# Softmax row multiplies of the last two batches on ScalarE, weights halved over two DMA queues, and a new order at both ends

### Which function is being tuned?

```python
def attn(x, Wr, Wf, Wc, Wo, ln_scale):
    r, f, c = silu(x @ Wr), sigmoid(x @ Wf), silu(x @ Wc)
    combine = lambda a, b: (a[0] * b[0], b[0] * a[1] + (1.0 - b[0]) * b[1])
    _, h = associative_scan(combine, (f, c), axis=1)
    return r * rmsnorm(h, ln_scale) @ Wo

def xattn(input1, input2, ...):
    theta_x = einsum("ld,bdt->btl", theta_w, input2) + theta_b
    phi_x = einsum("ld,bdt->blt", phi_w, input1) + phi_b[:, None]
    p = softmax(einsum("btl,bls->bts", theta_x, phi_x), axis=-1)
    g_x = einsum("ld,bdt->btl", g_w, input1) + g_b
    t_x = einsum("bts,bsl->blt", p, g_x)
    h = relu((t_x - mu) * rsqrt(var + EPS) * ln_gamma + ln_beta)   # mu, var over axes 1 and 2
    return einsum("ol,blt->bot", out_w, h) + out_b[None, :, None] + input2

def ffn(x, weight, bias, gamma, beta):
    return einsum("bsi,oi->bso", layernorm(x, gamma, beta), ternary_quantize(weight)) + bias

x = x + attn(layernorm(x), ...)
x = x + xattn(layernorm(x), ctx, ...)
x = x + ffn(x, ...)
```

### What does the change do?

In the last two batches (m0 and m1) the multiply of the softmax rows by the inverse sums is done by ScalarE in place of VectorE; in all other batches it stays on VectorE. The gate weights f and r are loaded in two halves, one behind x on each of the two DMA queues (SyncE's and ScalarE's), and of c each queue loads a half; a wait for f or r now needs both halves. ScalarE's `load_table` stands at its start. The start and tail lists of every engine have a new order; no call but the eight `scale_prob` changes its engine. The diff, cut to its core (the lists of GpSimd, and the rest of those of the other engines, are reordered in the same manner; indentation is cut by four):

```diff
             load_first_x()
-            load_weight(prob[:, :, :], rows(wf), w_here[F])
-            load_weight(res[:, :, :], rows(wr), w_here[R])
+            load_weight(prob[:, 0:2, :], rows(wf)[:, 0:2, :], w_here[F])
             load_weight(cx[:, :, :], rows(wc)[:, 0:2, :], w_here[C][0])
-            load_weight(fin[:, :, :], rows(wc)[:, 2:4, :], w_here[C][1])
+            load_columns()
+            load_weight(res[:, 0:2, :], rows(wr)[:, 0:2, :], w_here[R])
             load_ffn()
             load_projection(0)
+            load_projection(1)
             load_x(1)
-            load_projection(1)
-            load_out_w()
-            load_columns()
             load_projection(2)
             load_wo()
+            load_out_w()
+            first_ctx()
             load_wide()
-            first_ctx()
             first_res(0)
             first_res(1)
...
+        rows = lambda w: w.rearrange("(k p) n -> p k n", p=P)
+
+        def load_weight(dst, src, done):
+            act.dma_start(dst, src).then_inc(done, 16)
...
-            act.wait_ge(w_here[C][k // 2] if m == C else w_here[m], 16)
+            act.wait_ge(w_here[C][k // 2] if m == C else w_here[m], 16 if m == C else 32)
...
+        def scale_prob(u, n, k):
+            m = u.at(n)
+            act.wait_ge(u.rinv_done, m * KT + (k + 1) + u.before.rinv_done)
+            act.activation(u.prob[:, k, :], u.prob[:, k, :], ACT.Copy, scale=u.rinv[:, k:k + 1])\
+               .then_inc(u.prob_done, 1)
...
             load_half_x()
+            load_weight(prob[:, 2:4, :], rows(wf)[:, 2:4, :], w_here[F])
+            load_table()
+            load_weight(fin[:, :, :], rows(wc)[:, 2:4, :], w_here[C][1])
+            load_weight(res[:, 2:4, :], rows(wr)[:, 2:4, :], w_here[R])
+            w_high(F, 0, prob[:, 0, :])
             norm_x(0, 0)
-            w_high(F, 0, prob[:, 0, :])
             norm_x(0, 1)
             w_high(F, 1, prob[:, 1, :])
             w_high(F, 2, prob[:, 2, :])
             w_high(F, 3, prob[:, 3, :])
...
+            theta_high(SB, m0)
             phi_high(SB, m0)
-            theta_high(SB, m0)
+            gt_copy(SB, m0, 0)
             norm_f(SA, m1, 1, 0)
-            gt_copy(SB, m0, 0)
-            fx_high(SA, m1, 1, 0)
             norm_f(SA, m1, 1, 1)
             g_high(SB, m0)
+            fx_high(SA, m1, 1, 0)
+            exp(SB, m0, 0)
             fx_high(SA, m1, 1, 1)
-            exp(SB, m0, 0)
+            exp(SB, m0, 1)
+            scale_prob(SB, m0, 0)
+            scale_prob(SB, m0, 1)
+            exp(SB, m0, 2)
+            exp(SB, m0, 3)
+            scale_prob(SB, m0, 2)
+            scale_prob(SB, m0, 3)
+            gt_copy(SA, m1, 1)
+            pt_high(SB, m0, 0)
+            pt_high(SB, m0, 1)
+            phi_high(SA, m1)
+            g_high(SA, m1)
+            pt_high(SB, m0, 2)
+            pt_high(SB, m0, 3)
             theta_high(SA, m1)
-            exp(SB, m0, 1)
-            phi_high(SA, m1)
-            exp(SB, m0, 2)
-            gt_copy(SA, m1, 1)
-            exp(SB, m0, 3)
             exp(SA, m1, 0)
-            g_high(SA, m1)
-            pt_high(SB, m0, 0)
+            scale_prob(SA, m1, 0)
             exp(SA, m1, 1)
-            pt_high(SB, m0, 1)
-            pt_high(SB, m0, 2)
+            relu_high(SB, m0)
+            scale_prob(SA, m1, 1)
             exp(SA, m1, 2)
-            pt_high(SB, m0, 3)
             exp(SA, m1, 3)
+            scale_prob(SA, m1, 2)
+            scale_prob(SA, m1, 3)
             pt_high(SA, m1, 0)
             pt_high(SA, m1, 1)
             pt_high(SA, m1, 2)
             pt_high(SA, m1, 3)
-            relu_high(SB, m0)
             centre_c(SB, m0, 0, 0)
-            relu_high(SA, m1)
             centre_c(SB, m0, 0, 1)
             z_high(SB, m0, 0)
             z_high(SB, m0, 1)
+            z_high(SB, m0, 2)
+            z_high(SB, m0, 3)
+            relu_high(SA, m1)
             square_c(SB, m0, 0, 0)
             square_c(SB, m0, 0, 1)
-            z_high(SB, m0, 2)
-            z_high(SB, m0, 3)
             centre_c(SA, m1, 1, 0)
+            centre_c(SA, m1, 1, 1)
...
+            turn_g(SB, m0, 0)
             score_high(SB, m0, 0, 0)
             score_low(SB, m0, 0)
-            turn_g(SB, m0, 0)
+            score_high(SB, m0, 0, 1)
+            score_low(SB, m0, 1)
+            score_high(SB, m0, 0, 2)
+            score_high(SB, m0, 0, 3)
+            score_low(SB, m0, 2)
+            score_low(SB, m0, 3)
+            theta_low(SA, m1, 0)
+            g_high(SA, m1, 1, 0)
             phi_high(SA, m1, 1, 0)
-            score_high(SB, m0, 0, 1)
-            theta_low(SA, m1, 1)
-            score_low(SB, m0, 1)
             phi_high(SA, m1, 1, 1)
-            score_high(SB, m0, 0, 2)
-            phi_low(SA, m1, 0)
-            score_low(SB, m0, 2)
-            phi_low(SA, m1, 1)
-            score_high(SB, m0, 0, 3)
-            score_low(SB, m0, 3)
-            g_high(SA, m1, 1, 0)
             g_high(SA, m1, 1, 1)
             g_low(SA, m1, 0)
+            theta_low(SA, m1, 1)
+            phi_low(SA, m1, 0)
             g_low(SA, m1, 1)
-            score_high(SA, m1, 1, 0)
-            score_low(SA, m1, 0)
-            score_high(SA, m1, 1, 1)
-            turn_g(SA, m1, 1)
-            score_low(SA, m1, 1)
-            score_high(SA, m1, 1, 2)
+            phi_low(SA, m1, 1)
             turn_prob(SB, m0, 0)
             turn_prob(SB, m0, 1)
-            score_low(SA, m1, 2)
             attend_high(SB, m0, 0)
-            score_high(SA, m1, 1, 3)
+            turn_g(SA, m1, 1)
             turn_prob(SB, m0, 2)
-            score_low(SA, m1, 3)
+            turn_prob(SB, m0, 3)
             attend_high(SB, m0, 1)
-            turn_prob(SB, m0, 3)
             attend_low(SB, m0, 0)
             attend_high(SB, m0, 2)
             attend_low(SB, m0, 1)
             attend_high(SB, m0, 3)
             attend_low(SB, m0, 2)
             attend_low(SB, m0, 3)
+            score_high(SA, m1, 1, 0)
+            score_low(SA, m1, 0)
+            score_high(SA, m1, 1, 1)
+            mean_over(SB, m0)
+            score_low(SA, m1, 1)
+            score_high(SA, m1, 1, 2)
+            second_over(SB, m0)
+            score_low(SA, m1, 2)
+            score_high(SA, m1, 1, 3)
+            score_low(SA, m1, 3)
+            attn_out_high(SB, m0, 0)
+            attn_out_high(SB, m0, 1)
+            attn_out_low(SB, m0, 0)
+            attn_out_low(SB, m0, 1)
             turn_prob(SA, m1, 0)
             turn_prob(SA, m1, 1)
             turn_prob(SA, m1, 2)
-            mean_over(SB, m0)
+            turn_prob(SA, m1, 3)
             attend_high(SA, m1, 0)
-            turn_prob(SA, m1, 3)
-            second_over(SB, m0)
             attend_high(SA, m1, 1)
             attend_low(SA, m1, 0)
             attend_high(SA, m1, 2)
...
             attend_high(SA, m1, 3)
             attend_low(SA, m1, 2)
             attend_low(SA, m1, 3)
+            turn_z_half(SB, m0, 0)
             mean_over(SA, m1)
-            attn_out_high(SB, m0, 0)
-            attn_out_low(SB, m0, 0)
             second_over(SA, m1)
-            attn_out_high(SB, m0, 1)
-            attn_out_low(SB, m0, 1)
+            turn_z_half(SB, m0, 1)
+            feed_high(SB, m0, 0)
+            feed_high(SB, m0, 1)
             attn_out_high(SA, m1, 0)
-            turn_z_half(SB, m0, 0)
             attn_out_low(SA, m1, 0)
             attn_out_high(SA, m1, 1)
             attn_out_low(SA, m1, 1)
-            feed_high(SB, m0, 0)
-            turn_z_half(SB, m0, 1)
-            feed_high(SB, m0, 1)
             feed_low(SB, m0, 0)
+            feed_low(SB, m0, 1)
             turn_z(SA, m1, 0)
             turn_z(SA, m1, 1)
-            feed_low(SB, m0, 1)
             feed_high(SA, m1, 0)
...
+            theta_low(SB, m0)
             phi_low(SB, m0)
-            theta_low(SB, m0)
             row_max(SB, m0, 0)
-            fx_low(SA, m1, 1, 0)
             g_low(SB, m0)
             row_max(SB, m0, 1)
-            fx_low(SA, m1, 1, 1)
-            theta_low(SA, m1)
+            fx_low(SA, m1, 1, 0)
             row_norm(SB, m0, 0)
             row_norm(SB, m0, 1)
             row_max(SB, m0, 2)
-            scale_prob(SB, m0, 0)
-            phi_low(SA, m1)
             row_max(SB, m0, 3)
             row_norm(SB, m0, 2)
-            scale_prob(SB, m0, 1)
-            row_max(SA, m1, 0)
+            fx_low(SA, m1, 1, 1)
             row_norm(SB, m0, 3)
-            scale_prob(SB, m0, 2)
-            scale_prob(SB, m0, 3)
-            row_max(SA, m1, 1)
-            row_norm(SA, m1, 0)
+            pt_low(SB, m0, 0)
+            pt_low(SB, m0, 1)
+            phi_low(SA, m1)
             g_low(SA, m1)
-            pt_low(SB, m0, 0)
-            row_max(SA, m1, 2)
-            pt_low(SB, m0, 1)
-            scale_prob(SA, m1, 0)
-            row_max(SA, m1, 3)
             pt_low(SB, m0, 2)
-            row_norm(SA, m1, 1)
             pt_low(SB, m0, 3)
```

(153 more changed lines are left out.)

345 lines of the change are left out of this document (168 added, 177 removed).

### What did one profiled run look like?

How to read it: one execution, slowest core, us unless ns; L and a number is a source line. 1 busy time by engine, 2 the same in 40 slices (tenths; PEclk the granted TensorE clock), 3 DMA queues, 4 the chain that set the end, 5 groups by cost and what they waited for, 6 DMA issues and landing times.

```text
span 734.3 us, 10755 instructions
## 1 busy us (share of the span) xinstructions
PE 700.6 (95%) x3298; PEld 554.1 (75%) x3298; DVE 614.3 (84%) x1383; ACT 450.4 (61%) x908; POOL 375.4 (51%) x518
## 2 busy tenths in 40 slices
PE   2999999999999999999999999999999999988986
PEld 2777777787777877788777877778777888666765
DVE  5988699987899688995999868996889958888794
ACT  4664667448666576556674586655855666446854
POOL 1255456544754546544475437545475444755503
PEclk9999999999999999999999999999999999999998
DMA  7710302131101402014020321114020110402002
GB/s 252 199 51 30 87 0 58 36 97 41 56 3 58 116 1 58 1 58 115 1 58 17 100 58 31 28 58 116 0 58 1 57 58 1 113 3 60 27 1 57
DMA packets 15928, 40.80 MB, mean 56 GB/s; under 512 B 4224, under 2 KB 4736, under 8 KB 15872
## 3 DMA queue, kind: packets, MB, share of 16 engines
q1 hardware_dynamic: 15712, 39.60, 19.2%
q10 hardware_dynamic: 160, 0.52, 0.3%
HBM read 31.73 MB, written 8.39 MB: 55 GB/s over the span
## 4 chain that ended last, share of the span: by engine, by line
PE 79%; DVE 12%; issue 4%; ACT 3%; POOL 1%; DMA 1%; DVEq 0%; SPq 0%; POOLq 0%; ACTq 0%
PE z L1389 11%; PE z L1395 10%; PE z L1392 10%; PE work L1627 4%; PE work L1618 4%; PE work L1547 3%; PE work L1414 3%; PE work L1420 3%; PE work L1415 3%; DVE cs L2198 2%; PE work L1529 2%; PE work L1438 2%; PE work L1553 2%; PE work L1439 2%; PE work L1554 2%
## 5 line engine op out<-in xcount | busy, mean ns | idle before, releaser
L566 POOL TENSOR_TENSOR per_row<-per_row,minus_half 128x2 f32<-128x2 f32 (+1 forms) x47 | 43.7, 933 | 91.3 <-DVE per_row L2251 53.0
L630 POOL TENSOR_TENSOR fs<-fs 128x512 f32<-128x512 f32 x24 | 33.9, 1412 | 59.5 <-ACT fs L913 59.2
L1389 PE MATMUL z<-xt_hi,wr_hi 128*128 128x512 f32 x128 | 54.6, 427 | 0.4 <-DVE r L2165 0.4
L1389 PE MATMUL z<-xt_hi,wf_hi 128*128 128x512 f32 x128 | 52.5, 410 | 0.0
L586 POOL TENSOR_TENSOR tt<-fs,cs 128x256 f32<-128x256 f32 x32 | 29.7, 931 | 42.3 <-DVE pt_lo L2259 21.1
L1392 PE MATMUL z<-xt_hi,wr_lo 128*128 128x512 f32 x128 | 51.3, 401 | 0.0
L1389 PE MATMUL z<-xt_hi,wc_hi 128*128 128x512 f32 x128 | 51.3, 401 | 0.0
L1395 PE MATMUL z<-xt_lo,wf_hi 128*128 128x512 f32 x128 | 51.2, 400 | 0.0
L1395 PE MATMUL z<-xt_lo,wr_hi 128*128 128x512 f32 x128 | 50.9, 398 | 0.0
L1392 PE MATMUL z<-xt_hi,wf_lo 128*128 128x512 f32 x128 | 50.7, 396 | 0.0
L1392 PE MATMUL z<-xt_hi,wc_lo 128*128 128x512 f32 x128 | 50.6, 396 | 0.0
(11 more groups left out here) (301 smaller groups left out, 2283.7 us busy)
## 6 DMA issues: line engine op xcount, KB each, us to landing
res<-in_x_dram SPq DMA_DIRECT2D x32, 256.0 KB, 4.0
cx<-in_ctx_dram SPq DMA_DIRECT2D x30, 256.0 KB, 3.7
out_dram<-fin SPq DMA_DIRECT2D x30, 256.0 KB, 4.0
x_in<-in_x_dram SPq DMA_DIRECT2D x14, 512.0 KB, 7.3
prob<-in_L_attn_Wf_dram SPq DMA_DIRECT2D x1, 1024.0 KB, 7.9
res<-in_L_attn_Wr_dram SPq DMA_DIRECT2D x1, 1024.0 KB, 9.8
prob<-in_L_ffn_weight_dram SPq DMA_DIRECT2D x1, 1024.0 KB, 4.9
res<-in_L_attn_Wo_dram SPq DMA_DIRECT2D x1, 1024.0 KB, 6.5
```

Source lines behind the costliest of these rows:

```text
L566: pool.tensor_tensor(out_ap, in_ap, minus_half[:, 0:width], ALU.pow).then_inc(done, 1)
L1389: pe.matmul(bank[:, :], w_hi[m][:, k, cut], xt_hi[:, k, :], start=(k == 0), stop=False)
```

### What were the times without the change?

| what | before |
|---|---|
| median of 3 runs | 737.54 us (737.28 to 737.61) |
| profiled execution | 736.42 us, of which the span shown is 734.3 us |
| granted TensorE clock, mean | 0.995 |
| TensorE busy | 700.6 us (95%) |
| VectorE busy | 614.3 us (84%) |
| ScalarE busy | 450.4 us (61%) |
| GpSimd busy | 375.4 us (51%) |
| chain that ended last | TensorE 79%, VectorE 12%, issue 4%, ScalarE 3%, GpSimd 1%, DMA 1% |
| TensorE's first wait (for normalised x) | 13.3 us |
| TensorE's waits from there to 90 us | 0.4, 0.2 and 0.2 us |

### Faster or slower?

New time over old: 1.0078, so slower.

The changed kernel takes 742.96 us (median of 6 executions, 740.38 to 745.72) against 737.41 us (736.32 to 737.81, also 6): 1.0078 times as long, 95% interval 1.0062 to 1.0094. The forecast was 734.0 us, 729.5 to 738.3.

A forecast was written before the change was run, and what follows sets the result against it. TensorE, busy for 95% of the span, was taken to bound most of the kernel, leaving gains only at the two ends. Sum: 0.5 + 1.0 + 2.0 = 3.5 us off 737.54, about 734.0 us, range 729.5 to 738.3.

The forecast's parts named there:

- Step on the stage of the last gates: Stage of the last full pair: 4.1 us stand open, but the order removes no VectorE work; 1.0 us of gain counted.
- Step on the last two batches: Last two batches: eight row multiplies to ScalarE take 3.0 us off full VectorE; 2.0 us of gain counted.
- Step on the head: Start: weight copy (0.52 us) ahead of both x tiles starts TensorE about 0.5 us earlier, if the weight has landed.
- booked as slack: Head: the halved weights and the rest of the head's order only fill slack, counted as 0.
- The way to the other side: Last two batches: m1's late softmax and layer norm leave TensorE idle, 3 us more idleness, about 740 us; no own chance.

### Why was the prediction wrong?

**The main cause.** The changed kernel is slower, 742.96 us against 737.41, mainly because of the new order in the second half of the stage of the last gates: n1's statistics, the last four gate products, the scan's last products and the mixing products (gated state times Wo). With the whole of that stage put back the kernel took 737.7 us, with its second half alone 739.0 us, with its first half alone 742.2 us; the fastest executions say the same, 740.4 us for the changed kernel, 736.3 for the one before, 736.0 with the whole stage put back and 736.0 with its second half. In the traces the stage takes 113.6 us where it took 110.9, and mixing begins 95.2 us after the last transposes of x in place of 92.3. Before, the four last gate products stood behind n1's statistics and filled the time in which VectorE, GpSimd and ScalarE make n1's layer norm and relu. The change does three of them earlier, and TensorE stands still for 3.3 us. This wait delays nothing by itself: the output product behind it starts 89.0 us after the transposes, and before it started 90.3 us after them. The loss comes behind it. From there to the first mixing product TensorE needs 6.2 us in place of 2.1: the fourth gate product stands among the output products, most of these run where the clock is low (0.63 us for a matmul in place of 0.40), VectorE takes the third tile of gate r out of its PSUM bank only behind n1's last residual, which waits for them, at 667.6 us, and the first mixing product waits the last 1.5 us for that.

That the loss is in this half is shown; how it divides between the steps is not. With the gate products alone put back the kernel took 739.1 us, but its stage was hardly shorter in the trace (113.5 us), since the wait only moved: 0.4 us for the relu, 2.2 for r. With the eviction put back as well mixing began on time, after 91.9 us, but the low clock then fell on the mixing products, the stage took 113.1 us and the kernel 740.0 us. The gains of single edits also add up to more than the loss of 5.6 us (5.2 for this stage, 2.4 for the order of the small loads alone), which stays open.

**Step on the stage of the last gates: 1.0 us of gain forecast, 2.7 us of loss in the trace, about 5 in the medians.** The prediction saw TensorE idle for 4.1 us there and booked 1.0 us of it as gain, its only reason for not booking more being that the new order removes no work of VectorE. That a new order can also lose stood at nothing, without a reason. It never asked which filler stood in front of which wait, nor what VectorE has to do before the next product may start. The diff answers the first: in TensorE's list `gates(i, 44, 4)` behind the second statistics product becomes one product ahead of the statistics, two between them and one in the middle of the output products. The idleness from 650 to 670 us rose from 4.1 to 6.9 us. In VectorE's list the eviction of r's third tile moves from behind its second to behind n1's last residual. This is the step that failed first and most.

**Step on the last two batches: 3.0 us less of VectorE, 2.0 us of it kept; measured, 0.7 us of loss in the trace.** The reading that VectorE was full (9.92 us of 10) was right, and it was relieved, by 3.8 us and not 3.0, since the 0.38 us counted for a multiply is only what stood of it in the chain. The term that fell is that this frees the end: a multiply takes 0.72 to 0.73 us on ScalarE and 0.48 on VectorE, and it stays in the chain from exponential to transpose, now behind the exponentials on the same engine. Moved alone in the old order, the eight multiplies made the kernel 2.4 us slower, 739.65 us against 737.27. The new order of these lists takes that back: where the clock stayed at 1.00 until 730 us the last two batches took 45.6 us with the whole of the new lists, and 46.2 before, with 10 us of these at a clock of 0.83. So at best 0.6 us were to be had, not 2.0, and where the clock fell with the new lists too, as in the changed kernel, 46.9 us. With the old lists of these batches, and the multiplies back on VectorE, the changed kernel took 741.1 us, within the noise of 743.0. The Trainium skill, page "VectorE: DVE Perf Modes", section "What auto-detection actually checks", says that VectorE takes a mode of two elements at a time when a single source and the destination are in SBUF, with outer dimensions that are even or equal. The traces agree in direction, at less than double the rate: this one-source multiply takes 0.48 us, a multiply of two tensors of the same shape 0.69.

**Step on the head (the start, with the weight's copy ahead of both tiles of x): 0.5 us of gain forecast; 0.1 us measured at the start, which has turned into a loss of 0.9 us by the time of the last pair's transposes.** The condition that the prediction named, that the weight has landed, was just not met: its half on one of the two queues landed 8.7 us after its issue, at 11.0 us, so that ScalarE, which now must copy it first, began with it only 0.07 us before the time at which it had begun with x, and TensorE started at 13.20 us in place of 13.27. In traces of other kernels with this head TensorE started at 13.0 to 14.0 us; in the three with the old head it was always 13.3. Worse is what stood nowhere in the prediction, the order of SyncE's loads, which was booked as slack: the loads of small vectors stand ahead of the ternary product's weight, and in one traced execution, of 742.3 us, of the kernel with the second half of the later stage put back, this weight took 10.3 us to land, against 4.9 to 5.2 us in all traces with the old head, and the last transposes stood 6 us late. With these loads put back the changed kernel took 740.6 us, and none of five executions more than 741.2. That is most of the way from its fastest execution, 740.4 us, to its median, 743.0. The Trainium skill, page "DMA: Bandwidth & Descriptors", section "Issuing engines are not separate DMA queues", says that transfers of all engines share the same 16 DMA engines, and that issuing from several saves only the issuing time. The traces agree: in one piece behind x the weight landed 7.8 to 7.9 us after its issue, and in halves on two queues the later half 8.6 to 9.7 us after.

**The way to the other side.** The prediction gave about 740 us for it, by m1's scores standing behind m0's attention. The result is 3 us above that, and for another reason: with the stage ahead put back, and those scores where the change puts them, the kernel took 737.7 us.

**Range and chances.** The time lies 4.7 us above the range. The range took the three steps' idle time as something that the change could only fill, so that all its losses had to come from one named rival.

### What carries over to other kernels?

Idle time of the bounding engine beside a new order is no gain by itself: for each wait name the filler that stands in front of it, before and after, and then what the other engines must do before the next product may start. Here filling one wait only moved the idleness to the next one, for a PSUM bank whose eviction stood late in VectorE's list. Moving an operation off a full engine helps only if it leaves the chain; compare its duration on both engines, and ask whose queue it then stands in. And read the order of loads at the start as a critical list: small transfers ahead of a large one, or a first copy that waits for a weight, show up less in the fastest execution than in the spread of the executions, so time several.

### What did the runs show of the hardware?

- The granted clock fell near such waits, and what it cost hung on the products that it fell on. Before, matmuls of 0.63 us in place of 0.40 were gate products that stood in a wait in any case (658.2 to 661.3 us); in the changed kernel they were output products and a gate product among them. From 660 to 670 us the granted clock was 0.83 in the changed kernel, and 0.62 and 0.66 in two other kernels with the same list and the same waits of 3.3 and 1.5 us there: their stage took 114.3 and 115.2 us in place of 113.6. Likewise the last two batches took 45.6 to 45.7 us or 46.8 to 46.9 with one and the same lists; in the longer ones the clock was 0.83 from 720 to 730 us, in the shorter ones 1.00; what decides between the two is not shown. Differences of a microsecond between single traces are not to be trusted here.
- With the loads of small vectors ahead of it, a transfer of 1 MB took 5.1 to 10.3 us from issue to landing in seven kernels' traces, without them ahead 4.9 to 5.2 us in four. Six of these eight loads, of 0.5 to 2 KB, took 8.7 to 10.9 us each when they stood there, and 3.9 to 7.9 us in their old place.
